# On TensorE, the sum over the states and the output projection move to the end of a slot

### What is the reference?

```python
# 3 sequences per image, L = 1024 positions, D_INNER = 256, D_STATE = 16
dbl = xc @ x_proj_W.T
dt = softplus(dbl[..., :DT_RANK] @ dt_proj_W.T + dt_proj_b)
Bs, Cs = dbl[..., DT_RANK:DT_RANK + D_STATE], dbl[..., DT_RANK + D_STATE:]
def step(h, inp):
    dt_t, B_t, C_t, x_t = inp
    h = h * exp(dt_t[..., None] * A) + (dt_t * x_t)[..., None] * B_t[:, None, :]
    return h, einsum('nds,ns->nd', h, C_t)          # the sum over the states
y = ys + xc * D
y = y * silu(z)
return y @ out_proj_W.T                             # the output projection
```

### What was edited?

`scan_pe` keeps only the spreading of B, at the start of an even slot. The sum over the states and the output projection go into a new function, `scan_pe_sums`, which is called in the same (odd) slots, but after the preparation's and the others' instructions of that slot. What follows them in the program is the spreading of B of the next even slot. No instruction is added or taken away, and no wait is changed; only TensorE's order within odd slots is.

```diff
@@ -855,7 +855,10 @@
             if slot % 2 == 0:
                 if n + BC_AHEAD < STEPS:
                     scan_pe_bc(pe, n + BC_AHEAD)
-            else:
+
+        def scan_pe_sums(pe, slot):
+            n = slot // 2
+            if slot % 2:
                 if 0 <= n - Y_LAG < STEPS:
                     scan_pe_y(pe, n - Y_LAG)
                 if unit_end(n, OUT_LAG) is not None:
@@ -1346,6 +1349,7 @@
                         scan_pe(pe, slot)
                         prep.upto(slot)
                         others.upto(slot)
+                        scan_pe_sums(pe, slot)
                     others.rest()
```

### What does the profiler show before the change?

How to read it: one execution, slowest core, us unless ns; L and a number is a source line. 1 busy time by engine, 2 the same in 40 slices (tenths; PEclk the granted TensorE clock), 3 DMA queues, 4 the chain that set the end, 5 groups by cost and what they waited for, 6 DMA issues and landing times. The chain is left out here.

```text
span 17470.4 us, 145820 instructions
## 1 busy us (share of the span) xinstructions
PE 13460.8 (77%) x45110; PEld 5717.1 (33%) x45110; DVE 13773.8 (79%) x16228; ACT 9138.4 (52%) x14169; POOL 10818.9 (62%) x6179
## 2 busy tenths in 40 slices
PE   6777777777777777877777777778777778777786
PEld 3333233333333332333333333323333333333332
DVE  4788877888777888778887778887788877888875
ACT  4455555555555555555555555555555555555553
POOL 3666655666656666556666566665566665666655
PEclk8888888888888888888888888888888888888887
DMA  1121111212111211112121112111121211122111
GB/s 52 61 68 64 63 63 55 70 62 70 62 61 61 69 63 64 63 55 69 63 68 63 62 60 68 64 64 63 56 69 63 69 62 61 60 69 64 62 63 48
DMA packets 393263, 1100.01 MB, mean 63 GB/s; under 512 B 59507, under 2 KB 116597, under 8 KB 392231
## 3 DMA queue, kind: packets, MB, share of 16 engines
q1 hardware_dynamic: 392361, 1089.18, 19.2%
HBM read 930.35 MB, written 46.33 MB: 56 GB/s over the span
## 5 line engine op out<-in xcount | busy, mean ns | idle before, releaser
L814 POOL TENSOR_TENSOR hs<-hs,cc 128x1024 f32<-128x1024 f32 x3072 | 7276.5, 2370 | 3336.8 <-DVE hs L801 3212.9
L760 PE MATMUL PY<-hs,ident 128*128 128x512 f32 x12288 | 7008.0, 700 | 638.0 <-POOL hs L814 528.7
L778 ACT ACTIVATE da<-dt,neg_a 128x512 f32<-128x512 f32 x6144 | 4077.9, 713 | 5363.9 <-DVE hs L801 4514.7
L760 PEld LDWEIGHTS PY<-hs,ident 128*128 128x128 f32 x12288 | 2650.5, 222 | 3606.1 <-issue 2564.8
L788 DVE TENSOR_TENSOR PD<-u,PBB 128x512 f32<-128x512 f32 x3072 | 2126.4, 692 | 1082.8 <-PE PBB L750 925.9
L750 PE MATMUL PBB<-bc_s,sel 96*128 96x512 bf16 x3072 | 1308.5, 428 | 1476.0 <-DVE hs L801 1268.0
L789 DVE TENSOR_TENSOR PBB<-u,PBB 128x512 f32<-128x512 f32 x3072 | 2114.4, 688 | 4.7 <-issue 4.4
L810 POOL COPY carry<-hs 128x2 f32<-128x2 f32 x1536 | 337.3, 220 | 2822.2 <-DVE hs L801 2822.1
L801 DVE TENSOR_TENSOR_SCAN hs<-da,carry,PD 128x512 f32<-128x512 f32 x1536 | 1956.1, 1273 | 2.9
L801 DVE TENSOR_TENSOR_SCAN hs<-da,carry,PBB 128x512 f32<-128x512 f32 x1536 | 1926.6, 1254 | 0.0
L801 DVE TENSOR_TENSOR_SCAN hs<-da,PD 128x512 f32<-128x512 f32 x1536 | 1860.0, 1211 | 7.8 <-ACT da L778 5.1
(11 more groups left out here) (214 smaller groups left out, 16642.2 us busy)
## 6 DMA issues: line engine op xcount, KB each, us to landing
cc<-c_rows SPq DMA_DIRECT2D x1536, 512.0 KB, 3.7
work<-f_rows SPq DMA_DIRECT2D x396, 256.0 KB, 4.0
work<-xp SPq DMA_DIRECT2D x396, 54.0 KB, 1.9
f_rows<-work SPq DMA_DIRECT2D x33, 416.0 KB
st<-xn SPq DMA_DIRECT2D x99, 128.0 KB, 2.4
x_back<-x_kept SPq DMA_DIRECT2D x33, 384.0 KB, 4.1
f_rows<-work SPq DMA_DIRECT2D x33, 384.0 KB
sq<-zc SPq DMA_DIRECT2D x396, 32.0 KB, 1.9
```

What stands on the lines that cost most here:

```text
L760: ins = nc.tensor.matmul(PY[:, t, :], ident[:], hs[:, n % NH, t, :], start=(s == 0), stop=(s == DS - 1))
L778: ins = nc.scalar.activation(da[:, n % NS, t, :], dt[:, t, half(hf)], ACT.Exp, scale=neg_a[:, t, s:s + 1])
L814: nc.gpsimd.tensor_tensor(hs[:, n % NH], hs[:, n % NH], cc[:, q % NC, n % PER].unsqueeze(1).broadcast_to([128, DT_T, HALF]), ALU.mult).the ...
```

### How long did it take before?

| | before |
|---|---|
| median of 3 runs | 17488.01 us (17471.62 to 17493.57) |
| profiled execution | 17472.17 us |
| its span | 17470.4 us |
| VectorE (DVE) busy | 13773.8 us, 79% |
| TensorE (PE) busy | 13460.8 us, 77% |
| GpSimd (POOL) busy | 10818.9 us, 62% |
| ScalarE (ACT) busy | 9138.4 us, 52% |
| granted TensorE clock, mean | 0.864 |

### What did the forecast say?

VectorE was taken to bound the kernel for much of the span, stopping where TensorE hands over late. Added 240 us less removed 190 us made it 50 us longer: 17540 us, between 17340 and 17730.

### Did it help?

Change in run time: +2.0%.

| | before | after |
|---|---|---|
| median | 17481.41 us (17471.62 to 17493.57, 4 runs) | 17822.69 us (17806.56 to 17828.02, 4 runs) |
| ratio to before | | 1.0195, 95% interval 1.0182 to 1.0207 |
| span of the profiled execution | 17470.4 us | 17804.8 us |
| TensorE busy | 13460.8 us | 13730.2 us |
| TensorE not busy (span less busy) | 4009.6 us | 4074.6 us |

A forecast was written before the change was run, and what follows sets the result against it.

The forecast's parts named there:

- the likelier one of the forecast: Whole kernel: slower by over 0.2%, chance 0.45, against 0.37 for faster by over 0.2% and 0.18 for within 0.2%.
- TensorE's work stays the same, only waits can change: TensorE between two spreads of B: same work in another order, nothing added or removed, so only waits change, on both sides.
- The sum waits less for GpSimd, 130 us of TensorE's time are used: Odd slots: preparation and others run during the sum's 528.7 us wait for GpSimd; a quarter, 130 us, is gained.
- VectorE's waits at the ends of chains (the preparation and the other stages) shorten by 60 us: Preparation and other stages: results come up to one sum (1.88 us) earlier, so VectorE's waits for them shorten by 60 us.
- In the preparation L614 and L630 begin to wait about 1.55 us each, L622 loses 1.88 us, L611 loses its wait.: Preparation matmuls, no longer separated by the sum as before: about 3.4 us of TensorE idle for each of 192 units.
- Of 660 us of new TensorE idle time in the preparation, 30%, 200 us, reach VectorE: Preparation, 192 units: 660 us of new TensorE idle time, of which 30%, 200 us, reaches VectorE where TensorE is late.
- the side of the gain: Removed waits, 190 us: 130 us from the sum's wait for GpSimd, 60 us from VectorE's waits for preparation and other stages.
- The last sum of a unit: 40 us: End of a unit: its last sum, for which VectorE already waits, falls behind the others of its slot, about 40 us more.
- the forecast had 240: Added waits, 240 us: 200 us of preparation idle time reaching VectorE and 40 us for the last sum of a unit.

### Why was the prediction wrong?

The forecast was 17540 us, 50 us slower; measured were 17822.69 us, 341 us slower and outside the range of 17340 to 17730. The direction was the likelier one of the forecast, the size was wrong.

**The main cause.** Ahead of the change, the sum (L760) was work that TensorE did while ScalarE or VectorE prepared the operand of the matmul behind it. Behind the change TensorE meets that matmul first, waits with nothing to do, runs the next matmuls at a lower clock, and does the sum afterwards. Where TensorE is the late engine, VectorE then waits for the spread of B (L750, the matmul whose result its next product needs): 1624.5 us where it was 925.9 us. Of the 96 places of the sum in an image (one in each odd slot), six make the loss. With the sum first again in these six and last in the other 90, the kernel took 17484.97 us, a ratio to before of 1.0002 (0.9993 to 1.0012); with the sum last in these six alone it took 17905.65 us.

What stands ahead of the sum in the six: in four a matmul whose operand is late (L386, L421, and L630 in two units). In the fifth L445 waits, but hardly longer than before (1.44 us for 1.36): there the output projection ahead of it waits longer for GpSimd (2.64 us for 1.28), behind a skip that is late itself, and L445 runs slower (5.40 us for 3.89). In the sixth the last sum of a unit stands behind four matmuls (L433, L434), and VectorE's skip (L826) waits 3.36 us longer for it.

Point by point:

- *TensorE's work stays the same, only waits can change.* The count stayed at 45110 matmul instructions, but their time did not: TensorE was busy 13730.2 us in place of 13460.8, its mean granted clock fell from 0.864 to 0.842, and its idle time grew by 65.0 us only. This point left the clock out. With useless matmuls put into five of TensorE's empty waits the changed kernel took 17660.19 us, 162 us less.
- *The sum waits less for GpSimd, 130 us of TensorE's time are used.* The wait fell by 118.0 us (528.7 to 410.7): right in size. That these reach the kernel's time in full, as the forecast's sum has it, no run shows.
- *VectorE's waits at the ends of chains (the preparation and the other stages) shorten by 60 us.* Too small: `dtm`, the end of the preparation, alone shortened by 223.4 us, and of the other stages `m2T` by 99.1, `work` by 69.1, `zc` by 38.6.
- *In the preparation L614 and L630 begin to wait about 1.55 us each, L622 loses 1.88 us, L611 loses its wait.* L630 waited 335.8 us in 193 times, 1.74 us each; L614 125.3 us in 161 times, 0.78 each; L622 grew by 157.0 us in all, 0.81 a unit; L611 kept 154.4 of 213.7 us. The mechanism was right, the size mixed.
- **Of 660 us of new TensorE idle time in the preparation, 30%, 200 us, reach VectorE, "where TensorE is the late one": the step that failed.** VectorE's wait for the spread grew by 698.6 us. The share was taken as an even one over 192 units. It is not: in a unit where TensorE has slack the same new waits cost 0.8 us in nine steps, and between steps 4 and 24 of an image the kernel lost 12.1 us in the mean of the images, 8.1 of them by matmuls that ran slower. It counted the preparation alone, whereas three of the six places stand behind waits of the other stages (L386, L421, L445), which the forecast had only on the side of the gain. And it priced a sum at 1.88 us, where sums behind a wait took up to 3.78 us.
- *The last sum of a unit: 40 us.* VectorE's wait for it grew by 51.8 us: right in size, but as a balance. In the first unit of an image it grew by 3.36 us, 107 us in 32 images; in the last unit it shrank by 2.67 us, 85 us in all.

Two misses cancel in part. In VectorE's waits the change took 750 us (698.6 and 51.8) where the forecast had 240, and gave back 430 us (`dtm`, `m2T`, `work` and `zc`) where it had 190 on the side of the gain. That the total missed by 283 us only is luck in part.

That the sum's place just ahead of the spread is what costs was my second guess, and it fell too: with the sum moved behind that spread in five of the six slots the kernel still took 17790.68 us. TensorE then makes up for its empty wait at the next spread or at a chain.

Not settled: of the 341 us the five filled waits gave back 162; how the rest divides between the sum's place behind a wait and a clock that still falls is open. And with the sum behind the preparation but ahead of the other stages the kernel is slower still (18057.02 us), which is shown only in part: the preparation's empty waits stay, VectorE's wait for `dtm` (354.5 us) does not shorten, and the wait for the spread grows at steps where the changed kernel lost little (3.09 us an image at step 90, 2.01 at step 24). Which link of that chain the other stages had shortened was not traced.

The Trainium skill, Perfetto Trace Analysis, "Optimization Strategy", says that the most contended engine can change between regimes of a kernel and that gaps are to be looked at within the regime of interest. The trace agrees: TensorE's share of busy time is 77% of the span both before and after, while the stretch from step 4 to 24 alone is 12.1 us an image longer.

### What carries over to other kernels?

On an engine that runs in order, work that is ready belongs ahead of an instruction that waits for another engine: there it fills the wait, and behind it it comes on top, if that engine is the late one. Judge a change of order slot by slot, at the places where the engine is late, and not by mean waits: here six of 96 slots held the whole loss, and with these put back the other 90 gave back as much as they took. A fixed order can be changed in some slots only, which is also the test.

### What did the runs show of the hardware?

An empty wait cost TensorE more than its own length here. At one of the six places (slot 27), with the sum behind it, L421 took 5.30 us behind 4.39 us of idle time and the sum after it 3.78 us; before, behind 2.67 us of idle time, L421 took 3.96 us, and most sums take 1.88 us. 3.78 to 1.88 is the ratio of the two clock levels, 1.2 and 2.4 GHz. With two useless matmuls in that wait there were two cases. In 14 of the 32 images they ran at the upper level (1.98 us), L421 took 3.31 to 3.72 us, and VectorE waited 1.01 to 1.94 us for the spread; in 14 others they ran at the lower level (3.78 us), L421 took 5.30 us, and VectorE waited 4.14 to 4.28 us. The same instructions in the same order thus cost VectorE over 2 us more at the lower level. The Trainium skill, TensorE: Matmul & The Clock Gate, Part 1, puts it so: "the default state is throttled, and activity releases the throttle"; the trace agrees in the first case, while in the second the added matmuls themselves ran throttled.

The mean granted clock of a run doesn't tell its time: the kernel with six slots put back has 0.846 and takes 17484.97 us, before has 0.864 and takes 17481.41 us. TensorE is busy 165.6 us longer in it (13626.4 for 13460.8) and the time is the same.
